# A softmax edge pass whose tiles each have their own columns of the sum bank

## The chip, the cores and the metric

The kernel runs on one core of one Trainium2 chip. Its time is the device time of one execution in microseconds; runs are compared by their median.

## The reference

Four graph layers run one after the other on 6250 nodes of 128 features and 100000 edges sorted by their target node `dst`. The change lies in the second layer, which has four heads. Cut to what matters:

```
Qr = Q[:, row]                                   # Q = x @ Wq, per head
logits = (Qr * K[:, col]).sum(-1) / scale
alpha = softmax(logits, axis=1)                  # over all edges, per head
agg = segment_sum(Qr * alpha[..., None], col)    # per head, over the target node
```

`row` is the source node of an edge and `col` its target. The softmax runs over all edges, so an edge pass can keep a running maximum per head and fade what it has summed so far whenever the maximum moves.

## The kernel before

The edges are cut into tiles of 128, and eight tiles (`C`) make a chunk. `softmax_edges` walks over the chunks in order; there are 98. All of its work for one chunk is spread over the engines, and each engine has its own program with semaphores between them.

Because edges are sorted, the targets of one tile lie close together. On the narrow path, which the inputs take when every tile's targets fit, a tile covers a window of `W_NARROW` = 16 nodes that begins at the tile's first target (`m.base_i`), and a chunk covers a window of `CW` = 128 nodes that begins at the first target of its first tile. `m.rel_i` holds the start of each tile's window relative to that of its chunk.

For a chunk, the work is:

- GpSimd gathers the source rows of the eight tiles (L926), up to ten chunks ahead; SyncE loads the keys of the chunk's 128 nodes.
- TensorE turns the rows (L2495), ScalarE copies them to SBUF (L2466), and TensorE multiplies them with the keys of each tile's 16 nodes and four heads (L2510).
- VectorE masks the products with a one-hot of the target (L2611), reduces them to logits (L2614 to L2617), and after TensorE has turned the column maximum (L2516) takes the new maximum (L2625 to L2627). TensorE spreads that to all partitions (L2521).
- VectorE subtracts the maximum (L2634 to L2638), ScalarE takes exponentials (L2471, L2472), and VectorE builds the weights: one-hot times exponential, 64 columns (four heads by 16 nodes) for each tile (L2647).
- TensorE sums, in `sums` (L2534): for each tile the gathered rows times the tile's 64 weight columns. All eight tiles add into one PSUM bank of 4 x 128 columns, each at its own window. Since windows overlap and leave gaps, `open_sums` first clears the bank with a product of zeros over 512 columns (`clear_bank`, L876).
- VectorE's `add` (L2657 to L2667) fades 16 nodes of the accumulator by the change of the maximum (L2661) and adds the whole bank of 128 nodes to `acc` at the chunk's window (L2665).

The order is skewed. In TensorE's `work`, the rows of the following chunk are turned, then the sums of the last chunk run, then the maximum of this chunk is turned, and then come the products of the following chunk with the spreading of the maximum in their middle. In VectorE's `work`, the logits and the maximum of this chunk come first, then `add` of the last chunk, the one-hot of the following one (L1190), the shift, the wait for the exponentials, the weights and the total. Banks, weights and keys have two buffers each.

`chunk_window` (L866) loads one base into a register; `bases_of` (L856) loads eight with one instruction. An operation whose address is in a register gets a step of its own on its engine's queue that makes the address. `wait_ge` on a value that depends on the loop's counter gets one that makes the value.

The attention edge pass of the first layer lies ahead and has a like shape. There VectorE loads the eight bases of a chunk and multiplies eight windows of 16 nodes (L1261), and adds a bank at a window of 128 nodes (L1284); TensorE's sums there are L1308 and L1309. `softmax_edges` is called once, from `build`.

Of the kernel before, what the change touches and what calls it, by code (L numbers as in the profile page):

```python
# [8 lines left out]
C = 8  # L9
# [14 lines left out]
CW = 128  # L24
G4 = 4
GN = G4 * P
HEADS = 4
# [11 lines left out]
ALU = mybir.AluOpType  # L39
# [3 lines left out]
ds = bass.ds  # L43
# [808 lines left out]
def bases_of(eng, nc, k, table, chunk, w, most=None):  # L852

    if w is not None:
        return [w * CW] * C
    _, values = nc.values_load_multi_w_load_instructions(  # L856
        table[0:1, ds(chunk * C, C)], engines=(eng.engine,), min_val=0, max_val=k.N - 1 if most is None else most,
        skip_runtime_bounds_check_because="setup_phase bounds the bases, and takes this path only where the others fit")
    return values


def chunk_window(eng, k, m, at):

    if at.w is not None:
        return at.w * CW
    return eng.value_load(m.base_i[0:1, ds(at.chunk * C, 1)], min_val=0, max_val=k.N - 1)  # L866
# [7 lines left out]
def clear_bank(pe, m, bank, cols):  # L874

    pe.matmul(bank[:, 0:cols], m.zeros[:], m.zeros[:].unsqueeze(1).to_broadcast([1, cols // P, P]), start=True, stop=False)  # L876
# [279 lines left out]
def edge_resources(nc, m, ctx, name, onehots=2, early=None, onehot_width=CW):  # L1156
    sb = lambda n, s, d: ctx.enter_context(nc.sbuf_tensor(name + n, s, d))
    sem = lambda n: new_semaphore(nc, m, name + n)
    s = Names()
    s.early = early  # L1160
    s.rows = m.rows if onehot_width == CW else early.rows
    s.onehot_wide = None
    s.onehot = [sb(f"onehot{b}", [P, C * onehot_width], F32) for b in range(onehots)]
    s.rows_free = [sem(f"rows_free{b}") for b in range(min(SHARED, len(s.rows)))]
    s.gathered = [[sem(f"gathered{b}_{q}") for q in range(PARTS)] for b in range(RING)] if early is None else early.gathered
    s.gathered_w = s.gathered if early is None else [[sem(f"gathered_w{b}")] for b in range(RING)]
    s.idx_ready, s.idx_seen = sem("idx_ready"), sem("idx_seen")
    s.agg_ready, s.agg_free, s.added = sem("agg_ready"), sem("agg_free"), sem("added")
    s.chain = sem("chain")
    return s, sb, sem  # L1170
# [1223 lines left out]
def softmax_edges(nc, k, m, acc, shift_row, top, den, early):  # L2394
# [5 lines left out]
    with ExitStack() as ctx:  # L2400
        s, sb, sem = edge_resources(nc, m, ctx, "e1_", onehots=1, early=early)
# [9 lines left out]
        p = sb("p", [P, C, HEADS], F32)  # L2411
# [8 lines left out]
        agg = [ps(f"agg{n}") for n in range(2)]  # L2420
# [6 lines left out]
        start, windows, top_row_seen = sem("start"), sem("windows"), sem("top_row_seen")  # L2427
# [15 lines left out]
        with nc.Block() as block:  # L2443
# [41 lines left out]
            @block.tensor  # L2485
            def _(pe):
                def path(wide):
                    W, G, per = shape(wide)
                    windows_of = lambda at: tile_windows(pe, nc, k, m, at)

                    def turn_rows(at):
                        wait_rows(pe, arrived(s, at), at.turn + 1)
                        for half in range(2):
                            for q in range(4):
                                ins = pe.transpose(t_ps[half][:, q * P:(q + 1) * P], s.rows[at.r][:, half * 4 + q, :], m.ident[:])  # L2495
                            ins.then_inc(turned, 1)

                    def products(at, rel, between=None):

                        pe.wait_ge(key_ready[at.b], 16 * (at.pair + 1))  # L2500
                        for g in range(per):
                            pe.wait_ge(x_free, at.n * per + g + 1)
                            to = x_ps[(at.b * per + g) % 2]
                            for q in range(G):
                                t = g * G + q
                                if t == C // 2 and between is not None:
                                    between()
                                if t % 4 == 0 or q == 0:
                                    pe.wait_ge(rows_T_ready, 2 * at.n + t // 4 + 1)
                                ins = pe.matmul(to[:, q * HEADS * W:(q + 1) * HEADS * W], rows_T[:, t, :],  # L2510
                                                key[at.b][:, :, ds(rel[t], W)], start=True, stop=True)
                            ins.then_inc(x_ready, 1)

                    def turn_maximum(at):
                        pe.wait_ge(col_ready, at.n + 1)
                        pe.transpose(max_ps[0:HEADS, 0:P], col_max[:], m.ident[:]).then_inc(col_turned, 1)  # L2516

                    def spread_maximum(at):
                        pe.wait_ge(top_row_ready, at.n + 1)
                        pe.sem_inc(top_row_seen, 1)  # L2520
                        pe.transpose(max_ps[:, P:P + HEADS], top_row[:], m.ident[0:HEADS, 0:HEADS]).then_inc(top_ready, 1)  # L2521

                    def open_sums(at):
                        pe.wait_ge(s.agg_free, at.n + 1)
                        clear_bank(pe, m, agg[at.b], HEADS * CW)

                    def sums(at, rel):
                        to = agg[at.b][:].rearrange("p (h w) -> p h w", w=CW)
                        for g in range(per):
                            pe.wait_ge(weights_ready, at.n * per + g + 1)  # L2530
                            part = weights[(at.b * per + g) % 2]
                            for q in range(G):
                                t = g * G + q
                                ins = pe.matmul(to[:, :, ds(rel[t], W)], s.rows[at.r][:, t, :],  # L2534
                                                part[:, q * HEADS * W:(q + 1) * HEADS * W], start=False, stop=(t == C - 1))
                            if g < per - 1:
                                ins.then_inc(weights_read, 1)
                        ins.then_inc(s.agg_ready, 1)

                    def begin(at):  # L2540
                        turn_rows(at)
                        products(at, windows_of(at))

                    def work(now, last, following):
                        if following:
                            turn_rows(following)
                            rel = windows_of(following)
                        if last:
                            last_rel = windows_of(last)
                            open_sums(last)  # L2550
                            sums(last, last_rel)
                        turn_maximum(now)
                        if following:
                            products(following, rel, lambda: spread_maximum(now))
                        else:
                            spread_maximum(now)

                    def finish(at):
                        open_sums(at)
                        sums(at, windows_of(at))  # L2560

                    def one(at):
                        begin(at)
                        work(at, None, None)
                        finish(at)

                    if wide:
                        over_chunks(pe, k, wide, one)
                    else:
                        walk(pe, begin, work, finish, RING1)  # L2570
                pe.sem_inc(s.agg_ready, RING)
                both_paths(pe, m, path)

            @block.vector
            def _(v):
# [7 lines left out]
                def path(wide):  # L2583
                    W, G, per = shape(wide)
# [70 lines left out]
                        ch.close(SHIFTS - 7)  # L2655

                    def add(at):  # L2657
                        base = chunk_window(v, k, m, at)
                        window, faded = acc[:, :, ds(base, CW)], acc[:, :, ds(base, W)]

                        v.tensor_tensor(faded, faded, over(fade[at.b][:], [P, HEADS, W]), ALU.mult).then_inc(s.added, 1)  # L2661
                        v.wait_ge(s.agg_ready, at.n + 1 + RING)
                        v.sem_inc(weights_read, 1)
                        v.wait_ge(s.added, 2 * at.n + 1)
                        v.tensor_tensor(window, window, agg[at.b][:].rearrange("p (h w) -> p h w", w=CW), ALU.add).then_inc(s.added, 1)  # L2665
                        v.wait_ge(s.added, 2 * at.n + 2)
                        v.sem_inc(s.agg_free, 1)  # L2667

                    def work(now, last, following):
# [662 lines left out]
```

## Time and profile before

| | us |
|---|---|
| median of 3 runs | 4123.43 |
| lowest and highest run | 4119.91 and 4124.2 |
| the profiled execution | 4126.4 |
| its span, first to last instruction | 4124.6 |
| TensorE busy | 3575.3 |
| VectorE busy | 2157.2 |
| GpSimd busy | 2763.9 |

The profile is one execution. PE is TensorE's matmul, PEld its weight load, DVE is VectorE, ACT ScalarE, POOL GpSimd; a q behind an engine means its queue's sequencer. Busy times leave out register steps, waits and branches. The ends of matmuls are modelled. The span is cut into 40 slices of 103 us in the page's second part, and a granted clock of 0.5 means the lower of TensorE's two levels, 1.2 GHz, and 1.0 the higher, 2.4 GHz. In a row of the timeline the bracket at the end gives the idle time of the engine just before the operation and what ended it; rows of one line that follow each other are merged, with their count behind the x. Each fp32 matmul of the sums is two instructions, so eight tiles are x16; where a window of the view ends earlier, the count is smaller.

### The profile page before, as it was taken

What the parts mean: (1) busy time and instruction counts of PE and PEld (TensorE: products, weight loads), DVE (VectorE), ACT (ScalarE), POOL (GpSimd) and SP (SyncE); (2) the same over time, 40 slices, a digit from 0 to 9 for tenths busy, and PEclk for the clock granted to TensorE, in tenths of its full rate; (3) what the DMA queues carried; (4) which work ended last, traced back from release to release, by engine and by line L of the source; (5) the groups of instructions that cost most, each with busy time, mean ns of one, the idle gap of its engine ahead of it and who ended that gap; (6) DMA issues with size and microseconds to landing.
All of it is one profiled execution on the core that took longest, in us unless ns stands there. A gap on an engine that the chain in (4) does not pass through costs nothing. (4 is left out here: it accounts for less than half of the span.)

```text
span 4124.6 us, 74884 instructions
## 1 busy us (share of the span) xinstructions
PE 3575.3 (87%) x20369; PEld 2978.4 (72%) x20370; DVE 2157.2 (52%) x6323; ACT 1312.8 (32%) x2001; POOL 2763.9 (67%) x2878
## 2 busy tenths in 40 slices
PE   4749999998579999999998958888888885999997
PEld 1538999998538888888887845556566664778786
DVE  4864444444365555555554865555555555544442
ACT  2320000000141111111111747666666664333331
POOL 4667777777437777777771126777777774777775
PEclk9765555555585555555555978877877776999998
DMA  5742222222373333333332234333333332222222
GB/s 149 237 134 53 55 54 54 54 55 54 104 242 83 78 80 78 78 80 78 78 79 82 58 97 142 113 107 110 109 107 107 112 107 63 54 56 65 60 59 61
DMA packets 271883, 374.06 MB, mean 91 GB/s; under 512 B 54094, under 2 KB 194949, under 8 KB 271493
## 3 DMA queue, kind: packets, MB, share of 16 engines
q0 software_dynamic: 89600, 183.68, 17.2%
q1 hardware_dynamic: 169833, 178.48, 14.1%
q10 hardware_dynamic: 12192, 8.91, 0.7%
q8 instruction: 106, 1.74, 0.2%
q14 instruction: 152, 1.25, 0.1%
HBM read 321.91 MB, written 48.96 MB: 90 GB/s over the span
## 5 line engine op out<-in xcount | busy, mean ns | idle before, releaser
L926 POOL DMA_INDIRECT m_rows<-table,e_idx x960 | 931.1, 970 | 296.8 <-issue 268.2
L926 POOL DMA_INDIRECT m_hT<-table,e_idx x560 | 531.0, 948 | 169.6 <-issue 148.8
L926 POOL DMA_INDIRECT e_rows<-table,e_idx x544 | 530.4, 975 | 167.3 <-issue 157.3
L1309 PE MATMUL e_agg<-e_weights,m_ones 128*128 128x32 f32 x1568 | 481.6, 401 | 0.0
L1309 PEld LDWEIGHTS e_agg<-e_weights,m_ones 128*128 128x128 f32 x1568 | 428.3, 333 | 0.0
L926 POOL DMA_INDIRECT m_more<-table,e_idx x336 | 318.5, 948 | 102.0 <-issue 83.8
L2510 PE MATMUL e_x<-e_key,e_rows_T 128*128 x1568 | 373.9, 420 | 2.4 <-DMA e_key<-key_dram 2.4
L2082 PE MATMUL e_z<-e_edge,e_w 128*128 128x512 f32 x392 | 252.3, 778 | 125.5 <-DVEq L2276 109.2
L2510 PEld LDWEIGHTS e_x<-e_key,e_rows_T 128*128 128x128 f32 x1568 | 352.3, 330 | 9.8 <-issue 7.5
L1576 ACT ACTIVATE e_counts<-e_count 128x468 bf16<-128x468 f32 x336 | 193.7, 579 | 335.4 <-PE e_count L1886 334.8
L2093 PEld LDWEIGHTS e_z<-e_w,e_filt 128*128 128x128 f32 x1568 | 244.6, 246 | 53.0 <-issue 53.0
L1308 PE MATMUL e_agg<-e_weights,m_more 128*128 128x16 f32 x896 | 264.3, 375 | 13.4 <-DVEq L1277 8.2
L1894 PE MATMUL e_out<-e_counts,m_parts 128*128 128x234 bf16 x2058 | 272.2, 272 | 0.0
L2093 PE MATMUL e_z<-e_w,e_filt 128*128 128x128 f32 x1568 | 267.4, 340 | 0.0
L1308 PEld LDWEIGHTS e_agg<-e_weights,m_more 128*128 128x128 f32 x896 | 242.2, 330 | 32.3 <-issue 32.3
L1234 ACT ACTIVATE e_pl<-e_diff 128x8 f32<-128x8 f32 x98 | 20.6, 210 | 735.0 <-DVE e_diff L1268 735.0
L2104 PE MATMUL e_agg<-e_onehot,e_message 128*128 128x16 f32 x1568 | 246.2, 302 | 9.2 <-DVE e_message L2288 9.2
L2104 PEld LDWEIGHTS e_agg<-e_onehot,e_message 128*128 128x128 f32 x1568 | 236.3, 238 | 17.4 <-issue 9.4
L1886 PE MATMUL e_count<-e_key_hot,e_low_hot 128*128 128x468 bf16 (+3 forms) x1344 | 237.2, 305 | 7.9 <-DVE e_key_hot L1719 7.9
L2471 ACT ACTIVATE e_p<-e_p 128x32 f32<-128x32 f32 x98 | 22.5, 229 | 685.9 <-DVEq L2639 685.9
L2534 PEld LDWEIGHTS e_agg<-e_weights,m_hT 128*128 128x128 f32 x928 | 199.0, 326 | 42.8 <-issue 42.8
L2082 PEld LDWEIGHTS e_z<-e_edge,e_w 128*128 128x128 f32 x392 | 82.5, 233 | 201.1 <-issue 93.2
(395 smaller groups left out, 6965.8 us busy)
## 6 DMA issues: line engine op xcount, KB each, us to landing
e_edge<-edge_T SPq DMA_DIRECT2D x98, 512.0 KB
lu_place<-lo_dram SPq DMA_DIRECT2D x49, 512.0 KB
e_key<-key_dram SPq DMA_DIRECT2D x98, 256.0 KB
m_rows<-table,e_idx POOLq DMA_INDIRECT x992, 2.5
key_dram<-key_out SPq DMA_DIRECT2D x13, 1024.0 KB, 4.8
m_hT<-table,e_idx POOLq DMA_INDIRECT x608, 2.5
e_rows<-table,e_idx POOLq DMA_INDIRECT x576, 2.5
table<-m_rows SPq DMA_DIRECT2D x26, 256.0 KB, 2.3
```

Of the source, the lines that this page charges most:

```text
L926: pool.indirect_dma_start(rows[:, t, :], None, table, bass.IndirectOffsetOnAxis(ap=idx[:, t:t + 1], axis=0)).then_inc(landed[t * len(lande ...
L1308: pe.matmul(to[:, 0, cols], s.rows[at.r][:, t, :], both[:, t, 0, :], start=False, stop=False)
L1309: ins = pe.matmul(to[:, 1:3, cols], m.ones[:], both[:, t, :, :], start=False, stop=(t == C - 1))
L1576: act.activation(counts[b][:, blocks, share * SHARE_COLS:(share + 1) * SHARE_COLS], place.rearrange("p (n w) -> p n w", w=SHARE_COLS), ACT ...
L1886: ins = pe.matmul(place[:, :, SHARE_FIRST[i]:SHARE_FIRST[i] + width], low_hot[q // SHARE][:, i, :], key_hot[q][:, first * width:last * wid ...
L1894: ins = pe.matmul(out_ps[b][:, 0:SUMS], nodes[:, part, block_no, :], counts[b][:, block_no, :], start=(i == 0), stop=(i == 3 * NB - 1))
L2082: ins = pe.matmul(z1[:, cols], w1[:], edge[at.b][:, cols], start=True, stop=True)
L2093: ins = pe.matmul(z2[at.b][:, cols], filt1[at.b][:, cols], w2[:], start=False, stop=(t % G4 == G4 - 1))
L2104: ins = pe.matmul(agg[at.b][:, ds(rel[t], W)], message[at.b][:, t * P:(t + 1) * P], s.onehot[at.b][:, t * W:(t + 1) * W], start=False, sto ...
L2471: act.activation(p[:], p[:], ACT.Exp).then_inc(p_ready, 1)
L2510: ins = pe.matmul(to[:, q * HEADS * W:(q + 1) * HEADS * W], rows_T[:, t, :], key[at.b][:, :, ds(rel[t], W)], start=True, stop=True)
L2534: ins = pe.matmul(to[:, :, ds(rel[t], W)], s.rows[at.r][:, t, :], part[:, q * HEADS * W:(q + 1) * HEADS * W], start=False, stop=(t == C - 1))
```

## The change

Only the narrow path changes; the wide path keeps its form behind `if wide`. Each tile's sum now opens and closes its own 64 columns of the bank (`start=True, stop=True`), tile t at columns 64t to 64t + 63, so tiles no longer meet in the bank, nothing is cleared, and TensorE takes no windows for the sums. VectorE's `add` loads the eight bases of the chunk, fades at the first of them as before, and adds the eight tiles one after the other at their places. Windows of neighbouring tiles can overlap, so each add waits for the one ahead, and the count that each chunk leaves on `s.added` grows from 2 to 9.

```diff
--- before.py
+++ after.py
@@ -2522,7 +2522,8 @@
 
                     def open_sums(at):
                         pe.wait_ge(s.agg_free, at.n + 1)
-                        clear_bank(pe, m, agg[at.b], HEADS * CW)
+                        if wide:
+                            clear_bank(pe, m, agg[at.b], HEADS * CW)
 
                     def sums(at, rel):
                         to = agg[at.b][:].rearrange("p (h w) -> p h w", w=CW)
@@ -2531,8 +2532,12 @@
                             part = weights[(at.b * per + g) % 2]
                             for q in range(G):
                                 t = g * G + q
-                                ins = pe.matmul(to[:, :, ds(rel[t], W)], s.rows[at.r][:, t, :],
-                                                part[:, q * HEADS * W:(q + 1) * HEADS * W], start=False, stop=(t == C - 1))
+                                of_tile = part[:, q * HEADS * W:(q + 1) * HEADS * W]
+                                if wide:
+                                    ins = pe.matmul(to[:, :, ds(rel[t], W)], s.rows[at.r][:, t, :], of_tile, start=False, stop=(t == C - 1))
+                                else:
+                                    ins = pe.matmul(agg[at.b][:, t * HEADS * W:(t + 1) * HEADS * W], s.rows[at.r][:, t, :], of_tile,
+                                                    start=True, stop=True)
                             if g < per - 1:
                                 ins.then_inc(weights_read, 1)
                         ins.then_inc(s.agg_ready, 1)
@@ -2546,7 +2551,7 @@
                             turn_rows(following)
                             rel = windows_of(following)
                         if last:
-                            last_rel = windows_of(last)
+                            last_rel = windows_of(last) if wide else None
                             open_sums(last)
                             sums(last, last_rel)
                         turn_maximum(now)
@@ -2557,7 +2562,7 @@
 
                     def finish(at):
                         open_sums(at)
-                        sums(at, windows_of(at))
+                        sums(at, windows_of(at) if wide else None)
 
                     def one(at):
                         begin(at)
@@ -2655,15 +2660,20 @@
                         ch.close(SHIFTS - 7)
 
                     def add(at):
-                        base = chunk_window(v, k, m, at)
-                        window, faded = acc[:, :, ds(base, CW)], acc[:, :, ds(base, W)]
+                        adds = 1 if wide else C
+                        bases = [chunk_window(v, k, m, at)] if wide else bases_of(v, nc, k, m.base_i, at.chunk, None)
+                        first = at.n * (adds + 1)
+                        faded = acc[:, :, ds(bases[0], W)]
 
                         v.tensor_tensor(faded, faded, over(fade[at.b][:], [P, HEADS, W]), ALU.mult).then_inc(s.added, 1)
                         v.wait_ge(s.agg_ready, at.n + 1 + RING)
                         v.sem_inc(weights_read, 1)
-                        v.wait_ge(s.added, 2 * at.n + 1)
-                        v.tensor_tensor(window, window, agg[at.b][:].rearrange("p (h w) -> p h w", w=CW), ALU.add).then_inc(s.added, 1)
-                        v.wait_ge(s.added, 2 * at.n + 2)
+                        for t, base in enumerate(bases):
+                            window = acc[:, :, ds(base, W)]
+                            part = agg[at.b][:].rearrange("p (t h w) -> p t h w", h=HEADS, w=W)[:, t, :, :]
+                            v.wait_ge(s.added, first + t + 1)
+                            v.tensor_tensor(window, window, part, ALU.add).then_inc(s.added, 1)
+                        v.wait_ge(s.added, first + adds + 1)
                         v.sem_inc(s.agg_free, 1)
 
                     def work(now, last, following):
```

## Rows read from the trace of the kernel before

**Rows 1.** The page, parts 1 and 2: busy us, and tenths in 40 slices

```profile
PE 3575.3 (87%) x20369; PEld 2978.4 (72%) x20370; DVE 2157.2 (52%) x6323; ACT 1312.8 (32%) x2001; POOL 2763.9 (67%) x2878
...
PE   4749999998579999999998958888888885999997
...
PEclk9765555555585555555555978877877776999998
```

**Rows 2.** Table of windows, the softmax edge pass; its first line names the columns

```profile
core 0: us, PE busy (x) PEld busy (x) DVE busy (x) ACT busy (x) POOL busy (x), PEclk, DMA share, GB/s
1250.00:2224.00 974.00, 949.20 (x4167) 850.37 (x4166) 534.68 (x1846) 135.81 (x386) 706.36 (x751) 0.51 0.29 76
```

**Rows 3.** Timeline, one period: start us, us, engine, line, operation, tiles, idle time before

```profile
1601.06 0.69 DVE L2647 TENSOR_TENSOR e_weights<-e_onehot,e_p 128x512 f32<-128x512 f32 x1 [0.45 <-ACT e_fade L2472]
...
1601.16 0.60 PE L876 MATMUL e_agg<-m_zeros 1*128 1x512 bf16 x1
...
1601.89 3.67 PE L2534 MATMUL e_agg<-e_weights,m_hT 128*128 128x64 f32 x16
...
1605.35 0.42 PE L2516 MATMUL e_max<-m_ident,e_col_max 128*4 128x128 f32 x1
...
1605.81 0.28 DVE L2625 TENSOR_REDUCE e_new_max<-e_max 4x1 f32<-4x128 f32 x1 [1.22 <-PE e_max L2516]
...
1607.45 0.23 DVE L2661 TENSOR_TENSOR m_acc<-m_acc,e_fade 128x64 f32 x1 [0.86 <-DVE e_top_row L2627]
...
1607.75 0.69 DVE L2665 TENSOR_TENSOR m_acc<-m_acc,e_agg 128x512 f32 x1
...
1611.02 0.69 DVE L2647 TENSOR_TENSOR e_weights<-e_onehot,e_p 128x512 f32<-128x512 f32 x1 [0.45 <-ACT e_fade L2472]
...
1611.84 0.47 PE L2534 MATMUL e_agg<-e_weights,m_hT 128*128 128x64 f32 x1
```

**Rows 4.** Timeline: weights and sums, the first and the last of 92 like periods

```profile
1262.24 0.70 DVE L2647 TENSOR_TENSOR e_weights<-e_onehot,e_p 128x512 f32<-128x512 f32 x1 [0.45 <-ACT e_fade L2472]
...
1263.08 1.32 PE L2534 MATMUL e_agg<-e_weights,m_rows 128*128 128x64 f32 x5 [0.54 <-DVE e_weights L2647]
...
2219.72 0.69 DVE L2647 TENSOR_TENSOR e_weights<-e_onehot,e_p 128x512 f32<-128x512 f32 x1 [0.45 <-ACT e_fade L2472]
...
2220.54 1.75 PE L2534 MATMUL e_agg<-e_weights,m_hT 128*128 128x64 f32 x7 [3.69 <-DVE e_weights L2647]
```

**Rows 5.** Timeline, a period in which the granted clock rose

```profile
1312.22 0.69 DVE L2647 TENSOR_TENSOR e_weights<-e_onehot,e_p 128x512 f32<-128x512 f32 x1 [0.45 <-ACT e_fade L2472]
...
1312.35 0.39 PE L876 MATMUL e_agg<-m_zeros 1*128 1x512 bf16 x1
...
1313.04 1.99 PE L2534 MATMUL e_agg<-e_weights,m_hT 128*128 128x64 f32 x16 [0.31 <-DVE e_weights L2647]
...
1316.26 0.28 DVE L2625 TENSOR_REDUCE e_new_max<-e_max 4x1 f32<-4x128 f32 x1 [0.55 <-PE e_max L2516]
```

**Rows 6.** L2534's steps on TensorE's queue: duration ns min/median/max, first and last start

```profile
L2534 PEldq FUSED_REGOPS  x784: 37/37/42, 1250.7 to 2221.3; - x196
```

**Rows 7.** Timeline, the attention edge pass, around one chunk's add and products

```profile
701.35 0.61 PE L1309 MATMUL e_agg<-e_weights,m_ones 128*128 128x32 f32 x2
...
702.10 0.80 DVE L1284 TENSOR_TENSOR m_acc<-m_acc,e_agg 128x128 f32 x3 [2.24 <-PE e_agg L1309]
...
704.37 1.00 DVE L1261 TENSOR_TENSOR e_masked<-e_onehot,m_ad 128x16 f32<-128x16 f32 x8 [0.84 <-DVE e_onehot L1190]
```

**Rows 8.** Groups by line, VectorE, softmax edge pass: busy us, mean ns, idle before

```profile
L2665 DVE TENSOR_TENSOR m_acc<-m_acc,e_agg 128x512 f32 x97 | 66.8, 689 | 7.0
...
L2661 DVE TENSOR_TENSOR m_acc<-m_acc,e_fade 128x64 f32 x98 | 22.4, 229 | 86.7 <-DVE e_top_row L2627 85.9 <-DVE m_den L2654 0.8
```

**Rows 9.** Groups by line, VectorE, attention edge pass, 400 to 1000 us

```profile
L1267 DVE SCALAR_TENSOR_TENSOR e_uv<-e_uv 128x16 f32<-128x16 f32 x78 | 13.7, 176 | 2.7
L1265 DVE TENSOR_TENSOR e_uv<-m_tl,e_ade 128x16 f32<-128x16 f32 x78 | 13.7, 175 | 9.6
```

## The prediction

> **What bounds the kernel now.** I read the page first. TensorE is busy 87% of the span and VectorE 52%, and in the slices from the thirteenth to the twenty-first TensorE shows nines while its granted clock stands at five tenths, the 1.2 GHz level [rows 1]. The softmax edge pass lies there: the table of windows gives, for 1250 to 2224 us, TensorE 949 us of 974, VectorE 535 us, clock 0.51 [rows 2]. 98 chunks in 974 us are 9.94 us each.
>
> From that alone TensorE would be the bound. The timeline of one period says otherwise [rows 3]; the reader should look at who follows whom. VectorE ends the weights at 1601.06 + 0.69 = 1601.75 and TensorE's sums begin at 1601.89, 0.14 later; one period on it is 1611.71 and 1611.84. Of the 98 periods, 92 have the first matmul of the sums 0.13 to 0.14 us behind the weights; the first and the last of them are in [rows 4]. In [rows 3] the product of zeros ends at about the same moment as the weights (1601.76), so one period can't decide between the two. [rows 5] can: there the product of zeros ends at 1312.74, the weights at 1312.91, and the sums begin at 1313.04, again 0.13 behind the weights and 0.30 behind the zeros. The sums wait for VectorE; the product of zeros lies in the shadow of that wait.
>
> So a loop through two engines sets the period [rows 3]: sums and the turning of the maximum on TensorE, 1601.89 to 1605.81 (3.92); then VectorE alone from L2625 to the end of the next weights, 1605.81 to 1611.71 (5.90); then 0.13 until the next sums. 3.92 + 5.90 + 0.13 = 9.95. VectorE's add of the last chunk (L2661, L2665) stands in the middle of those 5.90. TensorE's transposes, products and the product of zeros fill those 5.90 and set nothing.
>
> A page reads this the other way: the Trainium skill, Perfetto Trace Analysis, section "Identifying the Most-Contended Engine", says to find the engine with the highest occupancy, TensorE by its weight loads, and to improve that one first. In this stretch weight loads are busy 850 of 974 us and VectorE 535, so by that rule a matmul taken off TensorE shortens the pass; that is rival D below.
>
> **Part 1: no product of zeros.** 98 matmuls of 0.60 us leave TensorE [rows 3]. Their cover is the weights' wait, so they are worth nothing while VectorE decides. The windows of the last chunk are no longer loaded on TensorE's queue; that load too runs ahead of the wait, and I take nothing for it. One gain lies on the path: the sums now have fixed destinations. Before, each sum's address was made by a queue step of 37 ns [rows 6], and the first such step stands behind the wait for the weights. A plain wake between the engines takes 0.04 (L2516 ends at 1605.77, L2625 begins at 1605.81) against 0.13 here, so I take -0.09 per chunk; the bounds are 0 and -0.09.
>
> **Part 2: one load of eight bases for one of one.** Before L2661 VectorE idles 0.86 us, in which its queue loads one base [rows 3]. In the attention pass the same engine loads eight bases of a chunk before its eight products, and the idle time there is 0.84 [rows 7]. I take 0, bounds 0.02 to either side.
>
> **Part 3: eight adds for one.** Before: the fade takes 0.229 us (128x64), the add 0.689 (128x512) [rows 8], and the gap between them is 1607.75 - (1607.45 + 0.23) = 0.07 [rows 3]: together 0.99. After: the fade, then eight adds of 128x64. No row shows such an add from PSUM, but the place of the operand costs nothing at 512 columns (0.69 for L2665 with PSUM and for L2647 without, [rows 3]), so I take the fade's 0.229 for each. The cost that decides is the gap, since every add waits for the one ahead. The first uses the fade's base and keeps the gap of 0.07. Each of the other seven has a base of its own, so a queue step makes its address. Three rows bound the gap. A chained operation whose queue holds nothing but the wait follows at 2.7 / 78 = 0.035 us (L1267). One with a register step between the wait and the operation follows at 9.6 / 78 = 0.123 (L1265) [rows 9]. An add into a window at a register's address (L1284) begins at 702.10 behind a TensorE operation that ends at 701.35 + 0.61 = 701.96, that is 0.14, where the plain wake was 0.04 [rows 7]. The code asks for the wait first and the add, with its address, second, as L1284 does, so I take 0.13; the low end is 0.035, the high end 0.15. The value that each wait compares with must be there before the wait, so it is made while the add ahead runs, and I charge nothing for it.
>
> Fade and first add: 0.229 + 0.07 + 0.229 = 0.53. Seven more: 7 x (0.13 + 0.229) = 2.51. Together 3.04, against 0.99: **+2.05 us** per chunk, all inside the 5.90. Queued behind the adds on VectorE are the next one-hot (L1190), the shift, and through ScalarE's exponential the weights (L2647) for which TensorE waits; the adds write the window of one chunk and nothing else can run between them. TensorE gets slack, ScalarE and the gathers already have it. At the low gap the block is 0.53 + 7 x 0.264 = 2.38, that is +1.39.
>
> **Sum.** 97 periods at 2.05 - 0.09 = 1.96 give 190 us, the last add, behind the last sums, 2 more: +192. The profiled execution took 4126.4 us, 3.0 over the median of the runs; 4126.4 + 192 = 4318.4, less 3.0 gives **4316** against a median of 4123.4. A period should be 11.9 us.
>
> **Rivals.** B, *short gaps*: if the addresses are made ahead of the waits, the gap is 0.035 to 0.07 and the price per chunk is 1.39 - 0.09 = 1.30 or, at 0.07, 2.62 - 0.99 - 0.09 = 1.54; x98 is 127 to 151: 4251 to 4275. For it: the add of before followed the fade at 0.07 without a step of its own. Against: eight different bases can't share one address.
>
> The Trainium skill, VectorE: DVE Perf Modes, section "The DRAIN you can't avoid", says that a semaphore after every operation of a chain costs nothing extra; with no gap at all the block would be 9 x 0.229 = 2.06 and the time by that rule some 4219. The rows of this trace show a gap in every chain, so I give it no share of its own.
>
> C, *the clock*: with less to do TensorE might be granted 2.4 GHz. [rows 5] shows what that brings: the sums take 1.99 us in place of 3.67, but the turning of the maximum then waits for VectorE's column maximum, and L2625 begins 3.22 behind the start of the sums in place of 3.92. That is 0.70 a period, 68 in all: 4248. For it: the clock did rise in such a stretch. Against: its mean stayed at 0.51 with TensorE at 97% [rows 2], and the change only takes work from it.
>
> D, *faster*: TensorE paces the pass, and VectorE's 4.4 us of idle time per chunk take up the adds. Each chunk then loses the product of zeros, 98 x 0.60 = 59: 4065. It decides from the point where the zeros end later than the weights. For it: TensorE is busy 97%, and in [rows 3] both end within 0.01 us. Against: [rows 5], and that the adds lie between L2627 and L1190 on the chain itself, where VectorE's idle time lies elsewhere.
>
> E, *not the path that runs*: the wide path keeps the old form. Then nothing moves, 4123. Against: the sums have 64 columns and the fade 64, which is the narrow form.
>
> **How the numbers follow.** Forecast 0.74 (4300 to 4345: no gain on TensorE adds 9, a gap of 0.15 adds 14, and a few for the turn of a longer loop), B 0.13, C 0.06, D 0.03, E 0.02, and 0.02 for slower still. The forecast alone holds less than 8 in 10, so the range reaches to the low end of B: 4249 to 4345. A measurement here tells about 0.2% (8 us) from no change: faster 0.03 (D), same 0.02 (E), slower 0.95.
>
> **What would show it.** Right: no 1x512 matmul in this pass; eight adds of about 0.23 us per chunk, 0.36 apart, from the fade's start to the last add's end 3.0; VectorE from L2625 to the weights near 7.9; the sums still at most 0.13 behind the weights; TensorE idle near 2 us ahead of its sums; period 11.9; clock at 0.5. Adds 0.26 to 0.30 apart speak for B, sums of 2 us for C, a period under 9.9 for D. Wrong: if the period stays near 10 with the adds in it, VectorE was not on the loop as I read it.

## The result, and the profile after

The changed kernel takes **4401.69 us** (median of 3 runs, 4401.39 to 4410.67) against 4123.43: 1.0678 times as long, 95% interval 1.0663 to 1.0693, or 278 us more. The forecast was 4316, 192 more; its range ended at 4345. The sign was right and the size was 86 us short.

First the page of the kernel after, parts 1 and 2, for [rows 1]:

```profile
PE 3520.4 (80%) x20271; PEld 2961.8 (67%) x20272; DVE 2267.1 (52%) x7009; ACT 1312.0 (30%) x2001; POOL 2781.2 (63%) x2878
...
PE   3849999996767777777777685888888887799998
...
PEclk7755555555865555555555598878777877899998
```

Then the table of windows for the softmax pass of the kernel after, columns as in [rows 2]:

```profile
core 0: us, PE busy (x) PEld busy (x) DVE busy (x) ACT busy (x) POOL busy (x), PEclk, DMA share, GB/s
1250.00:2500.00 1250.00, 904.12 (x4068) 844.50 (x4067) 641.22 (x2525) 135.79 (x386) 725.42 (x751) 0.51 0.24 60
```

TensorE's nines in the pass became sevens. It is busy 904 us as it was 949, but in 1250 us in place of 974, and its clock stayed at 0.51. It now waits.

The timeline of one period of the kernel after answers to [rows 3]. Read it from one start of the weights (L2652, before L2647) to the next:

```profile
1802.99 0.69 DVE L2652 TENSOR_TENSOR e_weights<-e_onehot,e_p 128x512 f32<-128x512 f32 x1 [0.45 <-ACT e_fade L2472]
...
1803.83 3.65 PE L2539 MATMUL e_agg<-e_weights,m_rows 128*128 128x64 f32 x16 [3.12 <-DVE e_weights L2652]
1803.90 0.16 DVE L2659 TENSOR_TENSOR m_den<-m_den,e_p_sum 128x4 f32<-128x4 f32 x1
...
1804.48 0.69 DVE L2616 TENSOR_TENSOR e_masked<-e_x,e_onehot 128x512 f32<-128x512 f32 x1 [0.41 <-DVE m_den L2659]
...
1807.27 0.42 PE L2516 MATMUL e_max<-m_ident,e_col_max 128*4 128x128 f32 x1
...
1807.73 0.28 DVE L2630 TENSOR_REDUCE e_new_max<-e_max 4x1 f32<-4x128 f32 x1 [1.25 <-PE e_max L2516]
...
1809.41 0.23 DVE L2668 TENSOR_TENSOR m_acc<-m_acc,e_fade 128x64 f32 x1 [0.87 <-DVE e_top_row L2632]
...
1809.71 2.70 DVE L2675 TENSOR_TENSOR m_acc<-m_acc,e_agg 128x64 f32 x8
...
1814.96 0.69 DVE L2652 TENSOR_TENSOR e_weights<-e_onehot,e_p 128x512 f32<-128x512 f32 x1 [0.45 <-ACT e_fade L2472]
```

This is the period that was forecast: 1814.96 - 1802.99 = 11.97 us (forecast 11.9). The block from the fade's start to the last add's end is 1809.41 to 1812.41, 3.00 (forecast 3.0). One add takes 0.222 by its group, so the gaps are (2.70 - 8 x 0.222) / 7 = 0.13 (forecast 0.13). The load of eight bases leaves VectorE idle 0.87, as one base did with 0.86.

But only part of the periods look so. In groups of four chunks, one turn of VectorE's loop, the medians are 15.21, 11.97, 12.38 and 11.97. The next period of the same timeline is the long one:

```profile
1815.88 0.16 DVE L2659 TENSOR_TENSOR m_den<-m_den,e_p_sum 128x4 f32<-128x4 f32 x1
...
1819.87 0.69 DVE L2616 TENSOR_TENSOR e_masked<-e_x,e_onehot 128x512 f32<-128x512 f32 x1 [3.83 <-issue]
...
1822.01 0.38 PE L2516 MATMUL e_max<-m_ident,e_col_max 128*4 128x128 f32 x1 [2.56 <-DVEq L2624]
...
1826.82 0.57 DVE L2675 TENSOR_TENSOR m_acc<-m_acc,e_agg 128x64 f32 x2 [0.35 <-DVE m_acc L2675]
...
1830.18 0.69 DVE L2652 TENSOR_TENSOR e_weights<-e_onehot,e_p 128x512 f32<-128x512 f32 x1 [0.45 <-ACT e_fade L2472]
```

Between L2659 and L2616 VectorE idles 3.83 us, against 0.41 in the period before, and what ended it is "issue": the engine waited for nothing that the profile shows. The loop's branch lies there. TensorE then waits 2.56 for the column maximum. The sixth and seventh add also stand 0.35 apart where the others stand 0.13.

The waits of the kernel after (us in total, times, longest) give the stall's count, one for each of 23 turns:

```profile
DVE e_masked L2616 <- issue: 88.8, 23, 4.1
...
PE e_max L2516 <- DVEq L2624: 59.6, 23, 2.8
```

The account: the mean period went from 10.00 us (97 periods from 1249.96 to 2219.72) to 12.85 (97 from 1249.61 to 2495.75), and 97 x 2.85 = 276 of the 278. Of that, 97 x (11.97 - 10.00) = 191 is the price that was forecast. The other 85 is what the periods of a turn have over 11.97: 74 in the first, where the branch lies, 10 in the third, 1 in the other two.

**The trace of before held the same row.** Its softmax loop, with 225 VectorE instructions from branch to branch, goes on 0.21 us behind its branch. Its attention loop, with 403, does not. The timeline of the kernel before, attention pass, and then its waits:

```profile
682.32 0.29 DVE L1190 TENSOR_TENSOR e_onehot<-m_iota_f,m_place_f 128x128 f32<-128x128 f32 x1 [3.23 <-issue]
```

```profile
DVE e_onehot L1190 <- issue: 37.8, 12, 3.5
```

The eight adds, their address steps and their waits make the softmax loop 304 instructions long. The theory for the runs: VectorE's longer code is not at hand at the turn and has to be fetched. In the page's part 3 of the kernel after, the packets and MB of the queue that fetches instructions say the same (before: 152 and 1.25):

```profile
q14 instruction: 268, 2.20, 0.2%
```

The trace also has these packets in their places. The view of DMA queues for the stall of the long period above, 1816.1 to 1820.6 us, has three of them:

```profile
q14 instruction: 3, 0.02, 1.8%
```

Behind each of the 23 taken branches of this loop VectorE's queue stands still for 2.80 to 3.39 us, and one or two such packets begin in that time. Behind the 23 of the loop of before it stands still for 0.21 to 0.24, and none does.

The Trainium skill, Runtime: NRT & Kernel Launch, section "Instruction fetch mechanics", states the rule: code comes in blocks of 256 instructions, and a taken branch whose target lies outside the current two blocks stalls until its block is fetched. The trace agrees, and sizes it: about 3 us a turn. It does not show blocks of that size: 2.20 MB in 268 packets is 8.2 KB each, and in the loop of the kernel after a new packet begins about every 125 of VectorE's instructions (at 51, 174 and 302 behind the branch); here the measurement decides.

### The profile page after: what moved, and what is told of

It reads as the page before. It is cut to its first block and busy times, and to the rows that moved or that the text cites. A ratio compares the mean times of both kernels' runs of the same rounds, so it can differ in the third digit from the quotient of the medians.

```text
span 4399.8 us, 75806 instructions
## 1 busy us (share of the span) xinstructions
PE 3520.4 (80%) x20271; PEld 2961.8 (67%) x20272; DVE 2267.1 (52%) x7009; ACT 1312.0 (30%) x2001; POOL 2781.2 (63%) x2878
## 3 DMA queue, kind: packets, MB, share of 16 engines
q0 software_dynamic: 89600, 183.68, 16.7%
## 5 line engine op out<-in xcount | busy, mean ns | idle before, releaser
L926 POOL DMA_INDIRECT m_hT<-table,e_idx x560 | 543.4, 970 | 287.0 <-issue 130.7
L2539 PE MATMUL e_agg<-e_weights,m_hT 128*128 128x64 f32 x928 | 211.5, 423 | 170.2 <-DVE e_weights L2652 170.2
L1308 PE MATMUL e_agg<-e_weights,m_more 128*128 128x16 f32 x896 | 264.5, 376 | 14.7 <-DVEq L1277 9.4
L2104 PE MATMUL e_agg<-e_onehot,e_message 128*128 128x16 f32 x1568 | 236.9, 295 | 8.7 <-DVE e_message L2288 8.7
L2104 PEld LDWEIGHTS e_agg<-e_onehot,e_message 128*128 128x128 f32 x1568 | 227.1, 231 | 17.0 <-issue 8.8
```

Source lines behind the costliest of these rows:

```text
L926: pool.indirect_dma_start(rows[:, t, :], None, table, bass.IndirectOffsetOnAxis(ap=idx[:, t:t + 1], axis=0)).then_inc(landed[t * len(lande ...
L1308: pe.matmul(to[:, 0, cols], s.rows[at.r][:, t, :], both[:, t, 0, :], start=False, stop=False)
L2104: ins = pe.matmul(agg[at.b][:, ds(rel[t], W)], message[at.b][:, t * P:(t + 1) * P], s.onehot[at.b][:, t * W:(t + 1) * W], start=False, sto ...
L2539: ins = pe.matmul(agg[at.b][:, t * HEADS * W:(t + 1) * HEADS * W], s.rows[at.r][:, t, :], of_tile, start=True, stop=True)
```

## The experiments

**The loop's length alone.** VectorE's loop in the kernel after over two chunks in place of four, 154 instructions:

```diff
-                        walk(v, make, work, add)
+                        walk(v, make, work, add, 2)
```

> The changed kernel with one edit: VectorE's loop in the softmax pass turns over two chunks of code, not four. In the changed kernel VectorE stands still for 3.2 us at each turn of that loop, behind the branch, and 0.4 us once inside a turn (period 15.2, 11.97, 12.4, 11.97 us). Theory 1, the code: a turn of four chunks has grown from 225 to 304 instructions and is loaded anew at every turn; two chunks are some 152 and stay loaded. Then every period is 11.97 and the time is 4401.7 - 24 x 3.6 = 4315 us (4305 to 4325). Theory 2, something that comes with every fourth chunk from outside (a gather, a key): the stall stays at every fourth chunk, 4402. Theory 3, a turn costs 3.2 us whatever its body: 48 turns, about 4480.

Measured 4337.09 (ratio 1.0507, 1.0493 to 1.0521): 65 us came back, and no wait of L2616 for "issue" is left. It is not 4315: every second period, the one with the branch, is 12.29 in place of 11.97.

**The same stall in the kernel before**, with no add changed: its loop over eight chunks, 441 instructions.

```diff
-                        walk(v, make, work, add)
+                        walk(v, make, work, add, 8)
```

> The kernel before with one edit: VectorE's loop in the softmax pass turns over eight chunks of code, not four; no add is changed. Theory 1, the code: 225 instructions a turn become some 450, the loop has 12 turns and each stands still for about 3 us behind the branch, of which 0.5 lies in the slack of VectorE's wait for the turned maximum: 12 x 2.5 to 3.6 = 30 to 43 us, 4153 to 4167. Theory 2, the stall belongs to the eight adds or to what comes from outside: 4123, within 0.2%.

Measured 4156.92 (1.0079, 1.0066 to 1.0093), 30 us over before, the low end of the 30 to 43 that were expected. Its waits have the row, here 11 times:

```profile
DVE e_masked L2611 <- issue: 38.9, 11, 3.9
```

So code length costs time without any change to the work. But size does not sort the loops: a later loop of before with 314 instructions (L1342) goes on 0.22 behind its branch and fetches nothing. Nor is that loop always free: in four of the runs below, whose edits move it (64 counts, 165 places, one base, and the shortened two-chunk kernel), its two turns fetch ten packets in each of these runs. Two runs asked for the place in the queue. They put plain semaphore counts ahead of the loop of the kernel after, 64 or 256 of them:

```diff
+                        for _ in range(64):
+                            v.sem_inc(pad, 1)
                         walk(v, make, work, add)
```

> After, with 64 plain semaphore counts on VectorE's queue ahead of its softmax loop, outside of it: the loop has the same 304 instructions and begins 64 places later in the queue. Size alone does not sort the loops of the traces: 225, 234 and 314 instructions turn without a stall (0.21 to 0.23 us), 304, 403 and 441 stall for 2.7 to 3.4 us. Theory, place: a loop stalls where its place in the queue makes it reach over one fetched block too many, and a shift changes that. Then the stall at the turn goes, a turn takes 0.2 us, and with 24 turns at 3.24 us the time falls by some 78 us: 4324 (4308 to 4335). The Trainium skill, Runtime: NRT & Kernel Launch, section Instruction fetch mechanics, names blocks of 256 instructions and a window of two of them; by that rule a loop of 304 stalls where it touches three blocks and not where it touches two. Rival, size or content alone: the stall stays, 4402 and 2 more for the counts (4398 to 4412).

> The control of the run with 64: 256 plain semaphore counts ahead of the loop in place of 64. Place, with blocks of 256 as in that run's page: the loop stands in its blocks as it did in after, the stall is back and the time is 4402 and some 8 for the counts: 4408 (4400 to 4418). Rival, that any counts ahead of the loop remove the stall, or that size alone decides: the same stall, or its absence, as with 64.

Measured **4323.18** with 64 (1.0478, 1.0464 to 1.0492) and **4421.96** with 256 (1.0718, 1.0704 to 1.0732). First the waits of the kernel with 64, then of that with 256:

```profile
DVE e_masked L2616 <- DVE m_den L2659: 51.3, 97, 0.9
```

```profile
DVE e_masked L2616 <- issue: 88.6, 23, 4.1
```

The same 304 instructions don't stall at one place and stall 256 places on as they did at first. The third period of a turn fell from 12.38 to 11.99 with 64, so the 0.4 inside the turn was fetching too. 4402 - 4323 = 79 us is the loop's place; 4323 is the time with the adds and without the stall. The 256 counts cost more than the 8 us expected: 4422 is 20 over after. They keep VectorE's queue for 24.4 us ahead of the pass (1240.76 to 1265.16), and the pass itself is as long as after's (1245.81 from the first weights to the last, against 1246.14). With 64 counts no packet begins behind any of the 23 branches; in the stretch 1250 to 2420 us its trace has 20 in all, where that of after has 136 in 1250 to 2500:

```profile
q14 instruction: 20, 0.16, 0.0%
```

```profile
q14 instruction: 136, 1.11, 0.3%
```

**Place in the attention pass.** Its loop of 403 instructions was moved by 90 counts, then by some 165 places, most of which a branch jumps over.

```diff
+                    for _ in range(0 if wide else 90):
+                        v.sem_inc(pad, 1)
                     over_chunks_lagged(v, k, wide, weigh, add, lambda w: next_window(v, m, windows, w), SHARED)
```

> Before, with 90 plain semaphore counts on VectorE's queue ahead of its loop in the attention pass; nothing of the softmax pass changes. That loop has 403 instructions and stalls for 2.7 to 3.0 us at each of 11 turns, and TensorE waits for VectorE (L1308 for L1277) 20.8 us in 11 waits in that pass. Place: at this distance the loop of 403 touches one block fewer, the loops of 225, 234 and 314 stay as they are, the 11 waits go, and the counts cost some 3 us: 4125 - 21 + 3 = 4107 (4098 to 4116). Rival, size alone: the stall stays and the time is that of before with 3 more (4122 to 4132).

```diff
+                    if not wide:
+                        again = v.value_load(m.narrow_i[:], min_val=0, max_val=1)
+                        with v.If(again != 1):
+                            for _ in range(160):
+                                v.sem_inc(pad, 1)
```

> Before, with 165 places put on VectorE's queue ahead of its attention loop: 160 semaphore counts that a branch jumps over, the branch, and the load of its condition. Nothing else changes and nothing is left out. With 90 places the loop of 403 instructions still stalled for 2.8 us a turn. If place decides for this loop too, it stalls at 0 and at 90 and has a stretch of places without a stall, as the loop of 304 has (stalls at 0 and at 256, none at 64). Worked out with blocks of 256, the stretch would lie from about 146 to 200 (an estimate; the blocks are those of the Trainium skill, Runtime: NRT & Kernel Launch, section Instruction fetch mechanics). Place: the stall goes from 2.8 to 0.2 us, TensorE's 11 waits of 1.9 us for VectorE go with it, the load and the branch cost some 4 us: 4124 - 21 + 4 = 4107 (4098 to 4117). Rival, a loop of 403 does not fit at any place: the stall stays, 4124 to 4132.

Measured 4120.32 (0.9992, 0.9983 to 1.0) and 4125.23 (1.0005, 0.9996 to 1.0014). Both missed: the stall stayed. The waits of each:

```profile
DVE e_onehot L1190 <- issue: 46.8, 12, 9.8
```

```profile
DVE e_onehot L1190 <- issue: 39.5, 12, 3.8
```

A loop of 403 stalled at all three places tried. By the rule of the Trainium skill's page Runtime: NRT & Kernel Launch, section "Instruction fetch mechanics", read as any two blocks of 256, one of the three places should have been free of it (an estimate); the measurement decides. The packets' own places fit better. In the loop of 304 as it stood in after, three borders between packets lie inside a turn (51, 174, 302); 64 places on, two should (some 115 and 240, an estimate). In the loop of 403, three or more lie inside a turn at each place tried (with 165 places at 106, 237 and 369), and at that spacing no place leaves it fewer. In all runs the loops that fetched at each turn are those with three borders or more inside. That this is the condition is read from these loops alone; no run was made to test it.

**The product of zeros.** TensorE's half of the change alone, in the kernel before; VectorE adds the bank in one step as before, so seven of the eight tiles land in the wrong columns of the accumulator (shown is the product; the sums write as in the change):

```diff
-                        clear_bank(pe, m, agg[at.b], HEADS * CW)
+                        if wide:
+                            clear_bank(pe, m, agg[at.b], HEADS * CW)
```

> The kernel before with TensorE's half of the change alone: no product of zeros, each tile opens and closes its own 64 columns; VectorE still adds the bank once. What this leaves out: the tiles are added where they do not belong. Theory 1, VectorE's weights decide when the sums begin: only the address step ahead of the sums goes, 0.09 x 97 = 9 us, 4115 (4108 to 4123). Rival D, TensorE paces the pass: 98 x 0.60 = 59 us or more, 4065 or less.

And the product put back ahead of the sums of the two-chunk kernel:

```diff
+                        else:
+                            pe.matmul(agg[at.b][:], m.zeros[:], m.zeros[:].unsqueeze(1).to_broadcast([1, HEADS, P]), start=True, stop=True)
```

> The two-chunk form of the changed kernel with the product of zeros put back ahead of the sums, where nothing needs it. Theory, it lies in the shadow of the weights: as the two-chunk kernel, 4337 within 0.2%. Rival, TensorE's queue is on the path: 98 x 0.60 = 59 us more, 4396.

Measured 4128.64 (1.0002, 0.9993 to 1.0011) and 4327.25 (1.0498, 1.0484 to 1.0512). Taking 98 x 0.60 us off an engine that is busy 97% gave nothing, and putting them back cost nothing (10 us less, if anything). The 9 us of the fixed destinations did not come either.

**The address steps.** The two-chunk kernel with all eight adds at the fade's base; the places of seven tiles are left out:

```diff
-                            window = acc[:, :, ds(base, W)]
+                            window = acc[:, :, ds(bases[0], W)]
```

> The two-chunk kernel with one edit: the eight adds all go to the place of the first tile, so no add needs an address of its own; what this leaves out is the places of tiles 1 to 7, so acc holds wrong sums. Theory 1, the address step lies in the gap: the gap falls from 0.131 to between 0.035 and 0.08 us, 7 x 0.05 to 0.096 = 0.35 to 0.67 a chunk, 35 to 66 us under the two-chunk kernel (4250 to 4280 if that one takes 4315). Rival, the gap is the wait for the add ahead and nothing else: as the two-chunk kernel.

Measured 4259.69 (1.0328, 1.0314 to 1.0342), 77 us under the two-chunk kernel. In its timeline the eight adds take 2.00 in place of 2.70:

```profile
1801.94 2.00 DVE L2675 TENSOR_TENSOR m_acc<-m_acc,e_agg 128x64 f32 x8
```

The gap is (2.00 - 8 x 0.222) / 7 = 0.03 with only a wait and 0.13 with an address behind it. 98 x 0.70 = 69 of the 77 us are that; the expected 35 to 66 took the step too cheaply.

**The gathers beside VectorE.** Why the two-chunk kernel has periods of 12.29 was put to GpSimd's gathers, moved by one edit of their marks:

```diff
-                    return ((s.chain, whole * SHIFTS + ((n + 1) * SHIFTS + 3)), (s.chain, whole * SHIFTS + ((n + 1) * SHIFTS + 6)),
-                            (logits_chain, whole * LOGITS_N + ((n + 2) * LOGITS_N + 4)))
+                    return ((s.chain, whole * SHIFTS + ((n + 1) * SHIFTS + 6)),) * 3
```

> two_chunks with the gathers of the softmax pass moved in time: the three marks that hold GpSimd's gathers back are all set to the shift's end (L2643), so eight gathers run in one row behind it and GpSimd idles while VectorE makes the member mask, the shift row and the copy of the maximum (L2603, L2639, L2641). Nothing is left out. In two_chunks those three take 165, 275 and 143 ns where GpSimd idles and up to 251, 461 and 210 where a gather runs, means 205, 334 and 172, and every second period is 0.32 us longer. If the gathers beside them are the cause, all three fall to their low values, no period of 12.29 is left, and the time is 16 us under two_chunks: 4321 (4315 to 4327). Rival: the alternation comes from the two places in the unrolled loop or the two buffers; then it stays and the time is 4337 within 0.2%. Bound by the means of before (166, 346, 174): only 4 us of what two_chunks lies above before can come from this.

Measured 4330.19 (1.0502, 1.0488 to 1.0517), and the expectation missed: the periods still alternate, 11.93 and 12.21. Two of the three operations became shorter (32.4 to 28.0 us in all, 16.7 to 14.5), the member mask longer (19.6 to 24.5). The gathers beside these three are not the cause of the alternation. The traces show where it belongs: in the two-chunk kernel the 48 periods that hold the loop's branch have a median of 12.29 and the 49 others 11.97; with the 64 counts, at four chunks a turn, 24 have 12.27 and 73 have 11.98. So the longer period is the turn's, not every second chunk's. The 0.47 us that the branch adds ahead of L2616 is taken up by the wait for the turned maximum; what stays lies later in the period, 0.10 of it ahead of the fade, where the queue has one step more. Why the rest is there stays open. It is worth some 12 us of the two-chunk run.

**Shortening VectorE's part of the loop.** Nine bases in one load during the logits, and the next one-hot ahead of the wait for the maximum (shown is the order of VectorE's work; the load itself and the use of its values are left out):

```diff
-                        logits(now)
-                        maximum(now)
-                        if last:
-                            add(last)
+                        loaded = logits(now, last)
                         if following:
                             make(following)
-                        shift(now)
+                        maximum(now)
+                        if last:
+                            add(last, loaded)
+                        shift(now, None if wide else loaded[-1])
```

This went on the kernel before, on the kernel without zeros (places of seven tiles left out), and on the two-chunk kernel.

> The kernel before with VectorE's part of the loop shortened and nothing else: the bases of the last and of this chunk are loaded in one go while the logits are reduced, not ahead of the fade and ahead of the shift, and the one-hot of the following chunk is made before VectorE waits for the turned maximum, not behind the add. That takes some 2.0 us off the 5.95 between the maximum and the weights (0.8 for the first load, 1.2 for one-hot and second load). Theory, a loop through both engines with TensorE's work beside it: TensorE's products, transposes and product of zeros end at almost the same moment as the weights, so it becomes the bound at once and the period falls only from 10.00 to about 9.75: 4127 - 24 = 4103 us (4095 to 4115). Rival, VectorE alone paces the pass: the whole 2.0 us come back, 98 x 2.0 = 196, about 3930.

> The same early loads and one-hot, on the kernel with TensorE's half of the change alone (no product of zeros, own columns, VectorE adds the bank once; the tiles' places are left out, so the sums are wrong). Theory: with VectorE out of the way the product of zeros gets its price; the period is 3.92 + 5.3 to 5.5 = 9.2 to 9.4, that is 0.4 to 0.6 us a chunk under the kernel with early loads and the product of zeros: 4045 to 4065 us. Rival, the product of zeros is worth nothing whatever the rest does: as that kernel, about 4103.

> The two-chunk form of the changed kernel with the same early loads (nine bases in one go) and early one-hot; its sums are right. Theory: VectorE's 7.93 to 8.24 us between the maximum and the weights fall by the same 2.0 to about 6.0, TensorE without the product of zeros needs 5.3 to 5.5, so VectorE still decides and the period is 3.92 + 6.0 + 0.14 = 10.05: 4337 - 98 x 2.0 = 4140 us (4120 to 4165), no better than the kernel before. Rival, the eight adds cost by their number wherever the rest of VectorE's work stands, and the loads were hidden: 4337.

Measured 4121.41 (0.9988, 0.9979 to 0.9996), 4113.1 (0.997, 0.9959 to 0.9982) and 4152.83 (1.0068, 1.0055 to 1.0081). On the two-chunk kernel the edit takes 184 us off, as expected: VectorE sets that period. On before it gives 4, where 4103 was expected (24 less), and without the zeros 4113 where 4045 to 4065 was: both missed, since other work stands at nearly the same period. In the timeline of before with the edit, the new maximum to the end of the weights is 4.05 in place of 5.90, but the sums no longer begin behind the weights:

```profile
1800.28 0.28 DVE L2635 TENSOR_REDUCE e_new_max<-e_max 4x1 f32<-4x128 f32 x1 [2.29 <-PE e_max L2516]
...
1803.64 0.69 DVE L2657 TENSOR_TENSOR e_weights<-e_onehot,e_p 128x512 f32<-128x512 f32 x1 [0.45 <-ACT e_fade L2472]
...
1805.87 0.60 PE L876 MATMUL e_agg<-m_zeros 1*128 1x512 bf16 x1
...
1806.40 2.85 PEld L2534 LDWEIGHTS e_agg<-e_weights,m_hT 128*128 128x128 f32 x13 [0.44 <-issue]
```

TensorE with its zeros is next, and behind it the gathers. Without the zeros, TensorE's transposes wait for gathered rows (84 times from 1250 to 2200 us, 87.7 us in all), and in the periods shown GpSimd has no idle time but 0.30 a gather:

```profile
1800.19 1.94 PE L2495 MATMUL e_t<-m_ident,m_hT 128*128 128x128 f32 x8 [0.77 <-DMA m_hT<-table,e_idx]
...
1810.34 1.94 PE L2495 MATMUL e_t<-m_ident,m_hT 128*128 128x128 f32 x8 [0.99 <-DMA m_hT<-table,e_idx]
...
1801.41 0.94 POOL L926 DMA_INDIRECT m_hT<-table,e_idx  x1 [0.30 <-issue]
1802.66 0.94 POOL L926 DMA_INDIRECT m_hT<-table,e_idx  x1 [0.31 <-issue]
```

One gather each 1.25 us is 10.0 us for eight. In the kernel before, three things stand at 10 us a chunk: the loop through VectorE, TensorE with its zeros, and the gathers. No kernel that computes the whole thing came out more than 0.2% under before.

## Why the prediction was short

- **VectorE paces the pass, the zeros are hidden: held.** Without the zeros 1.0002. Rival D, with 4065, falls. The run alone does not tell VectorE from the gathers, which stand at the same 10 us; the waits do. In the softmax pass of before TensorE waits only for VectorE (14.7 us from 1250 to 2200), and the adds put into VectorE's part lengthened the period by 1.97.
- **-0.09 for the sums' fixed destinations: missed.** The sums begin at 1803.83, 0.15 behind the weights' end at 1803.68, where it was 0.13 to 0.14 [rows 4], and the run without zeros gained nothing. Worth 9 us. The address step behind the wait was not what stood between the engines; what does is not shown.
- **Eight bases for one: held**, 0.87 against 0.86 [rows 3].
- **Eight adds: held.** Gap 0.13, block 3.00 against the 3.04 of the sum. That the period grew by 1.97 where the sum has 1.96 is in part luck: the 0.04 that the block fell short of its sum and the 0.09 of gain that did not come pull in opposite ways, and what made up the rest is not shown. Rival B is out for the eight bases as they are; with a single base the gap is the low bound from [rows 9], 0.03. The Trainium skill, VectorE: DVE Perf Modes, section "The DRAIN you can't avoid", has the semaphore in a chain free; the trace agrees to within that 0.03, and the dear part is the address.
- **"A few for the turn of a longer loop": the step that failed.** It was a term of the range, not of the sum, and took the turn's price from nothing. The change puts seven more adds, their address steps and waits, 79 instructions a turn, into VectorE's loop; at its place in the queue that loop stalls 3.8 us at each of 23 turns, because its code is fetched anew each time. The turn lies between weights and the next logits, a stretch with slack, and the slack covers only part: 79 us by the run with 64 counts against the kernel after. The row that shows it was in the trace of before, in the attention pass, a pass that was read for the gap of an add only.
- **The clock: as forecast** at 0.51. Rival E falls with the period itself.

With the loop moved by 64 places the kernel stands at 4323, 7 over the forecast and inside its range: the mechanism of the adds was right, with the two misses above in its size, and the code that they are made of was not counted.

## What to carry to other kernels

Count the queue instructions that an edit adds to a loop, address steps and waits with them, and look in the trace of before at what the same engine does behind the branches of its other loops: an idle time there put down to "issue" can be the price of a turn whose code is not at hand, and packets of the instruction queue in that time tell so. Shorter code took it away here, and so did moved code for the loop of 304, not for that of 403. Here a chain of small operations, each at a register's address, cost 0.10 us a link over the same chain at one address; fade and eight adds took 3.00 us where fade and one wide add took 0.99. Before an engine is relieved, ask what else has the same period: here three did, and taking one away gave nothing.

## What was not expected of the hardware

- VectorE idles 3.8 us at the turn of a loop of 304 instructions at one place in the queue and 0.9 at most 64 places on; loops of 403 (three places) and 441 (one) stalled wherever they stood, loops of 154, 225 and 234 nowhere, and one of 314 in some runs and not in others. In the stalls the instruction queue fetches packets of 8.2 KB.
- An add of 128x64 whose base is its own follows the add ahead after 0.13 us, one that shares the base after 0.03.
- 256 semaphore counts took VectorE's queue 24.4 us, 0.10 each, and made the kernel 20 us longer.
